# A conditioned ternary feed-forward layer: condition loaded as 32 half rows, two batches loaded one by one, fewer filler products, batch 7 scaled by two engines

### What is the reference?

```python
def _L0_cond_ref(v, q, W3, b3, W2, b2):
    q_emb = jax.nn.relu(q @ W3 + b3)
    n = v.shape[1]
    v_sum = jnp.sum(v, axis=1, keepdims=True)
    x = (n * v + v_sum) * q_emb[:, None, :]
    return jax.nn.relu(x @ W2 + b2)

def _L0_ffn_ref(x, weight, rram_variation):
    TH_X, SC_X = (0.33, 0.5)
    TH_W, SC_W = (0.2, 0.6)
    x_q = ternary_quantize(x, TH_X, SC_X)      # SC_X above TH_X, -SC_X below -TH_X, else 0
    w_q = ternary_quantize(weight, TH_W, SC_W)
    w_rram = w_q + rram_variation
    return jnp.einsum('bsd,od->bso', x_q, w_rram)

x = x + _L0_ffn_ref(_L0_cond_ref(x, cond_1024, W3, b3, W2, b2), weight, rram_variation)
```

### What was edited?

The condition is loaded by one transfer as 32 rows of 128 values instead of two of 16 rows of 256, and the weight w3 in two halves, on two queues. Batches 2 and 3 get a transfer set and a semaphore each. Of the filler products, one of 8 at the start, two of four between the products of q_ps and one of 4 behind them go. GpSimd begins its sums of w2 (`s_mix`) after the first batch's coefficients and not after the fourth's. Two of the four pieces of batch 7 are scaled by ScalarE; the first token sum no longer waits for the second one's inputs. On TensorE p4(1,1) goes ahead of project(0,0), and on VectorE finish(0,0) behind c21(1,1) and the transpose of batch 9.

```diff
--- before.py
+++ after.py
@@ -43,13 +43,12 @@
     NB = N // BLK
     HALF = NB // 2
     FQ = D // QUADS
-    CQ = C // QUADS
     OB = D // BLK
     DMA = 16
     TOK = 2 * N
     PAIRS = B // 2
     SLOTS = 3
-    WARM, WARM_2 = 8, 4
+    WARM, WARM_2 = 7, 3
     TH_X, SC_X = 0.33, 0.5
     TH_W, SC_W = 0.2, 0.6
 
@@ -59,7 +58,8 @@
     x_tiles = x_rows.rearrange("(i p) d -> p i d", p=P)
     out_tiles = out_rows.rearrange("(i p) d -> i p d", p=P)
     w2_chunks = w2.rearrange("(p j) n -> p j n", j=KD)
-    w3_chunks = w3.rearrange("(p j) n -> p j n", j=KC)
+    w3_chunks = w3.rearrange("(j p) n -> p j n", j=KC)
+    cond_rows = cond.rearrange("b (j c) -> (b j) c", j=KC)
     b2_chunks = b2.rearrange("(p j) -> p j", j=KD)
     b3_chunks = b3.rearrange("(p j) -> p j", j=KD)
     weight_split = weight.rearrange("(n t) (q f) -> q t n f", t=BLK, q=QUADS)
@@ -71,6 +71,8 @@
     TILES = 8
 
     VECTOR_SUMS = (0, 1, 2, 3, 6, 7)
+
+    XS_DONE = tuple((n + 1) * KD - (KD // 2 if n >= 7 else 0) for n in range(B))
     SCALAR_SUMS = tuple(n for n in range(B) if n not in VECTOR_SUMS)
 
     ctx = ExitStack()
@@ -103,8 +105,8 @@
         coef = sbuf("coef", [P, B, KD])
         q_scale = sbuf("q_scale", [P, B, KD])
         q_emb = sbuf("q_emb", [P, B, KD])
-        cond_in = sbuf("cond_in", [BLK, C])
-        condT = sbuf("condT", [P, KC, BLK])
+        cond_in = sbuf("cond_in", [BLK, P])
+        condT = sbuf("condT", [P, BLK])
         b2_col = sbuf("b2_col", [P, KD])
         b3_col = sbuf("b3_col", [P, KD])
         th_col = sbuf("th_col", [P, KD])
@@ -120,19 +122,21 @@
         hid_ps = [psum(f"hid_ps{m}", [P, TOK]) for m in range(4)]
         out_ps = [psum(f"out_ps{c}", [P, D]) for c in range(4)]
         q_ps = out_ps[0][:, 0:KD * B].rearrange("p (m b) -> p m b", m=KD)
+        condT_rows = condT[:].rearrange("p (b j) -> p j b", j=KC)
         COLS = (slice(0, D // 2), slice(D // 2, D))
 
         def chunk_columns(w, m):
             return w.rearrange("p (c m) -> p m c", m=KD)[:, m]
 
         s_x_first = [sem(f"first_batch_loaded{h}") for h in range(2)]
+        s_x_second = [sem(f"second_pair_loaded{b}") for b in range(2)]
         s_x_in = [sem(f"x_in_loaded{p}") for p in range(PAIRS)]
         s_x_res = [sem(f"x_res_loaded{g}") for g in range(GROUPS)]
         s_stored = [sem(f"stored{g}") for g in range(GROUPS)]
         s_cond = sem("cond_loaded")
         s_b2 = sem("b2_loaded")
         s_b3 = sem("b3_loaded")
-        s_w3 = sem("w3_loaded")
+        s_w3 = [sem(f"w3_loaded{k}") for k in range(KC)]
         s_w2 = [sem(f"w2_loaded{k}") for k in range(KD)]
         s_w = sem("weight_loaded")
         s_r = sem("rram_loaded")
@@ -197,8 +201,8 @@
                     sp.wait_ge(s_out, g * TILES + c + 1)
                     sp.dma_start(out_tiles[g * TILES + c], x_res[:, g % 2, c]).then_inc(s_stored[g], DMA)
 
-            sp.dma_start(cond_in[0:B], cond).then_inc(s_cond, DMA)
-            sp.dma_start(w3_sb[:], w3_chunks).then_inc(s_w3, DMA)
+            sp.dma_start(cond_in[:], cond_rows).then_inc(s_cond, DMA)
+            sp.dma_start(w3_sb[:, 0], w3_chunks[:, 0]).then_inc(s_w3[0], DMA)
             load_first(sp, 0, (0, 2))
             load_first(sp, 1, (0, 2))
             for k in range(KD):
@@ -206,7 +210,10 @@
             for q in (0, 2, 1, 3):
                 sp.dma_start(x_in[q * BLK:(q + 1) * BLK, 0, NB:2 * NB],
                              x_split[0, q, :, NB:2 * NB]).then_inc(s_x_in[0], DMA)
-            load_pair(1)
+            for b in range(2):
+                for q in (0, 2, 1, 3):
+                    sp.dma_start(x_in[q * BLK:(q + 1) * BLK, 1, b * NB:(b + 1) * NB],
+                                 x_split[1, q, :, b * NB:(b + 1) * NB]).then_inc(s_x_second[b], DMA)
             load_pair(2)
             for q in range(QUADS):
                 sp.dma_start(w_in[q * BLK:(q + 1) * BLK], weight_split[q]).then_inc(s_w, DMA)
@@ -250,7 +257,7 @@
             def block_of(rows, cols, j):
                 return w2_view[:, 2 * rows + j, 2 * cols:2 * cols + 2]
 
-            pool.wait_ge(s_coef, 4)
+            pool.wait_ge(s_coef, 1)
             for k in range(KD):
                 pool.wait_ge(s_w2[k], DMA)
             for j in range(2):
@@ -280,8 +287,7 @@
 
         @block.scalar
         def _(act):
-
-            act.dma_start(cond_in[B:BLK], cond).then_inc(s_cond, DMA)
+            act.dma_start(w3_sb[:, 1], w3_chunks[:, 1]).then_inc(s_w3[1], DMA)
             load_first(act, 0, (1, 3))
             load_first(act, 1, (1, 3))
             act.wait_ge(s_warm, 1)
@@ -329,6 +335,11 @@
             sum_and_scale(5)
             scale_summed(6)
             copy_p1(1, 0)
+            act.wait_ge(s_coef, len(VECTOR_SUMS))
+            for k in range(KD // 2, KD):
+                part = xT[:, 1, k, TOK + N:]
+                nc.scalar.activation(part, part, ACT.Identity, bias=coef[:, 7, k:k + 1],
+                                     scale=q_scale[:, 7, k:k + 1]).then_inc(s_xs, 1)
             copy_p1(1, 1)
             for h, cols in enumerate(COLS):
                 act.wait_ge(s_wT, h + 1)
@@ -347,7 +358,7 @@
             def transpose_batch(n):
                 s, cols = slot_of(n)
                 p, b = divmod(n, 2)
-                dve.wait_ge(s_x_in[p], DMA * QUADS)
+                dve.wait_ge(s_x_second[b] if p == 1 else s_x_in[p], DMA * QUADS)
                 if n >= 12:
 
                     dve.wait_ge(s_p[3], 2)
@@ -395,14 +406,16 @@
                 nc.vector.tensor_scalar(hid[:, 0, m, h * TOK:(h + 1) * TOK], hid_ps[m][:], b2_col[:, m:m + 1], TH_X,
                                         ALU.add, ALU.is_gt).then_inc(s_cls_hid, 1)
 
-            def token_sums_12(g):
+            def token_sum_1(g):
                 s = g % 2
-                dve.wait_ge(s_xs, KD * (7 if g == 1 else 4 * g + 3))
-                dve.wait_ge(s_xs_last, KD)
                 if g > 1:
+                    dve.wait_ge(s_xs, XS_DONE[4 * g + 3])
                     dve.wait_ge(s_p[5], 2 * (g - 1))
                 nc.vector.tensor_tensor(t_sum[:, 0], xT[:, s, 0:2, TOK:], xT[:, s, 0:2, 0:TOK],
                                         ALU.subtract).then_inc(s_tsum, 1)
+
+            def token_sum_2(g):
+                s = g % 2
                 if g > 1:
                     dve.wait_ge(s_p[6], 2 * (g - 1))
                 dve.wait_ge(s_tsum, 4 * (g - 1) + 1)
@@ -481,10 +494,9 @@
                                     w_in[:, rows].rearrange("p n (r j) -> p n j r", r=BLK)).then_inc(s_wT, 1)
 
             nc.vector.memset(warm[:], 0.0).then_inc(s_warm, 1)
-            dve.wait_ge(s_cond, 2 * DMA)
+            dve.wait_ge(s_cond, DMA)
             for q in range(QUADS):
-                nc.vector.transpose(condT[q * BLK:(q + 1) * BLK],
-                                    cond_in[:, q * CQ:(q + 1) * CQ].rearrange("p (r j) -> p j r", j=KC)
+                nc.vector.transpose(condT[q * BLK:(q + 1) * BLK], cond_in[:, q * BLK:(q + 1) * BLK]
                                     ).then_inc(s_condT, 1)
             prepare_first()
             prepare(1)
@@ -507,12 +519,16 @@
             quantize(1, 1)
             prepare(7)
             dve.wait_ge(s_coef, len(VECTOR_SUMS))
-            for k in range(KD):
+            for k in range(KD // 2):
                 part = xT[:, 1, k, TOK + N:]
                 nc.vector.tensor_scalar(part, part, q_scale[:, 7, k:k + 1], coef[:, 7, k:k + 1],
                                         ALU.mult, ALU.add).then_inc(s_xs_last, 1)
 
-            token_sums_12(1)
+            dve.wait_ge(s_xs, KD * 7)
+            dve.wait_ge(s_xs_last, KD // 2)
+            token_sum_1(1)
+            dve.wait_ge(s_xs, KD * 7 + KD // 2)
+            token_sum_2(1)
             quantize(1, 2)
             quantize(1, 3)
             token_sum_3(1)
@@ -531,9 +547,9 @@
             transpose_batch(8)
             sum_167(1, 1)
             c22(1, 1)
-            finish(0, 0)
             c21(1, 1)
             transpose_batch(9)
+            finish(0, 0)
             finish(0, 1)
             finish(0, 2)
             transpose_batch(10)
@@ -545,7 +561,8 @@
                 finish(0, c)
 
             for g in (2, 3):
-                token_sums_12(g)
+                token_sum_1(g)
+                token_sum_2(g)
                 c11(g, 0)
                 c11(g, 1)
                 token_sum_3(g)
@@ -591,14 +608,16 @@
             for _ in range(WARM):
                 nc.tensor.matmul(out_ps[3][:], warm[:, 0:P], warm[:], start=True, stop=True)
             pe.wait_ge(s_condT, QUADS)
-            pe.wait_ge(s_w3, DMA)
+            for k in range(KC):
+                pe.wait_ge(s_w3[k], DMA)
             for m in range(KD):
                 for k in range(KC):
-                    mm = nc.tensor.matmul(q_ps[:, m], chunk_columns(w3_sb[:, k], m), condT[:, k, 0:B],
+                    mm = nc.tensor.matmul(q_ps[:, m], chunk_columns(w3_sb[:, k], m), condT_rows[:, k],
```

(7 more changed lines are left out.)

### What did one profiled run look like?

How to read it: one execution, slowest core, us unless ns; L and a number is a source line. 1 busy time by engine, 2 the same in 40 slices (tenths; PEclk the granted TensorE clock), 3 DMA queues, 4 the chain that set the end, 5 groups by cost and what they waited for, 6 DMA issues and landing times.

```text
span 176.4 us, 1713 instructions
## 1 busy us (share of the span) xinstructions
PE 170.7 (97%) x560; PEld 119.1 (68%) x560; DVE 115.3 (65%) x135; ACT 60.3 (34%) x159; POOL 24.8 (14%) x24
## 2 busy tenths in 40 slices
PE   7799999999989999999999999999999999999994
PEld 2669998777645467687775655667765655768883
DVE  2257798999999987874469987446174541633433
ACT  2070462986102255989102998601100000000000
POOL 3000029999000730000000000000000000000000
PEclk9999999999999999999999999999999999999999
DMA  4999999999990199996581111121763013112334
GB/s 124 280 262 223 221 213 222 216 292 297 221 177 0 27 339 274 224 322 229 151 340 62 59 59 63 59 110 69 207 269 119 11 54 113 62 64 106 131 144 153
DMA packets 31016, 28.98 MB, mean 164 GB/s; under 512 B 1536, under 2 KB 22304, under 8 KB 31008
## 3 DMA queue, kind: packets, MB, share of 16 engines
q1 hardware_dynamic: 30336, 28.60, 62.2%
q10 hardware_dynamic: 608, 0.28, 0.7%
q0 software_dynamic: 64, 0.00, 0.0%
HBM read 20.48 MB, written 8.39 MB: 164 GB/s over the span
## 4 chain that ended last, share of the span: by engine, by line
PE 76%; DVE 14%; DMA 3%; issue 2%; POOLq 1%; POOL 1%; ACT 1%; SPq 0%; DVEq 0%
PE out_ps L687 33%; PE hid_ps L640 5%; PE hid_ps L680 5%; PE hid_ps L673 5%; DVE xT L357 5%; PE hid_ps L711 5%; PE hid_ps L716 4%; PE hid_ps L661 4%; PE hid_ps L618 4%; PE hid_ps L653 4%; PE hid_ps L625 4%; DMA w_sb<-in_L_cond_W 3%; PE out_ps L597 2%; DVE hid L395 2%; DVE x_sum L389 1%
## 5 line engine op out<-in xcount | busy, mean ns | idle before, releaser
L687 PE MATMUL out_ps<-wT_lo,hid 128*128 128x512 f32 (+1 forms) x128 | 56.8, 445 | 0.2 <-POOL wT_lo L278 0.2
L687 PE MATMUL out_ps<-wT_hi,hid 128*128 128x512 f32 (+1 forms) x128 | 49.5, 388 | 0.0
L303 ACT ACTIVATE xT<-xT,coef,q_scale 128x256 f32<-128x256 f32 x60 | 31.1, 590 | 8.4 <-DVE coef L391 8.0
L474 DVE SCALAR_TENSOR_TENSOR x_res<-out_ps,x_res 128x512 f32<-128x512 f32 x31 | 21.2, 684 | 18.7 <-PE out_ps L687 18.7
L357 DVE STREAM_TRANSPOSE xT<-x_in 128x1024 f32<-128x1024 f32 x15 | 30.7, 2055 | 3.8 <-DMA x_in<-in_x 3.8
L687 PEld LDWEIGHTS out_ps<-wT_hi,hid 128*128 128x128 f32 x128 | 24.1, 188 | 8.7 <-issue 4.3
L687 PEld LDWEIGHTS out_ps<-wT_lo,hid 128*128 128x128 f32 x128 | 24.1, 188 | 8.6 <-issue 3.1
L314 ACT ACTIVATE junk<-xT,q_emb 128x256 bf16<-128x256 f32 x40 | 19.8, 497 | 20.5 <-DVE xT L357 20.5
L721 PE MATMUL hid_ps<-xT,w_sb 128*128 128x512 f32 x32 | 13.9, 593 | 0.0
L721 PEld LDWEIGHTS hid_ps<-xT,w_sb 128*128 128x128 f32 x32 | 9.8, 309 | 3.6
L640 PE MATMUL hid_ps<-t_sum,s_mix 128*128 128x512 f32 x24 | 11.3, 595 | 0.6 <-DVE hid L395 0.6
(11 more groups left out here) (67 smaller groups left out, 172.2 us busy)
## 6 DMA issues: line engine op xcount, KB each, us to landing
x_res<-in_x SPq DMA_DIRECT2D x4, 2048.0 KB, 9.5
out<-x_res SPq DMA_DIRECT2D x31, 256.0 KB, 2.0
x_in<-in_x SPq DMA_DIRECT2D x28, 256.0 KB, 7.4
w_sb<-in_L_cond_W SPq DMA_DIRECT2D x4, 256.0 KB, 5.7
x_res<-in_L_ffn_weight SPq DMA_DIRECT2D x4, 256.0 KB, 7.5
x_res<-in_L_ffn_rram_variation SPq DMA_DIRECT2D x4, 256.0 KB, 7.3
w_sb<-in_L_cond_W SPq DMA_DIRECT2D x1, 512.0 KB, 4.6
x_in<-in_x SPq DMA_DIRECT2D x4, 128.0 KB, 6.2
```

The source lines that it names most:

```text
L303: nc.scalar.activation(part, part, ACT.Identity, bias=coef[:, n, k:k + 1], scale=q_scale[:, n, k:k + 1]).then_inc(s_xs, 1)
L474: nc.vector.scalar_tensor_tensor(x_res[:, g % 2, c], out_ps[i % 4][:], SC_X, x_res[:, g % 2, c], ALU.mult, ALU.add).then_inc(s_out, 1)
L687: mm = nc.tensor.matmul(bank[:, cols], hid[:, g % 2, k, c * P:(c + 1) * P], w[:, k, cols], start=(k == 0 and w is wT_lo), stop=(k == KD - ...
```

### How fast was the old version?

| | before |
|---|---|
| time, median of 3 | 178.41 us (178.25 to 178.79) |
| profiled execution's own time | 178.19 us |
| its span in the trace | 176.4 us |
| PE (matmul) busy | 170.7 us, 97% |
| DVE busy | 115.3 us, 65% |
| ACT busy | 60.3 us, 34% |
| POOL busy | 24.8 us, 14% |
| chain that ended last | PE 76%, DVE 14%, DMA 3% |

### What was predicted before the run?

From 63.36 us on TensorE never waits, so the end moves by as much as the project products begin sooner. 0.3 (start) + 0.7 (middle idle) + 0.1 (p4) = 1.1 us, to 177.3 us, range 176.4 to 178.7.

### Did it help?

New time over old: 0.988, so faster.

The kernel after takes 176.71 us (median of 6, 176.19 to 177.20) against 178.50 (6 runs, 178.25 to 179.16); the ratio is 0.988, 95% interval 0.985 to 0.992. The profiled executions differ by 1.37 us (176.82 against 178.19), their spans by 1.4 (175.0 against 176.4).

What follows compares the result with a forecast made beforehand.

Steps and rivals of the forecast that it cites:

- the wait ahead of the token sums: TensorE, middle: two of batch 7's four pieces leave VectorE, so most of 1.0 us idle goes; worth 0.7 us.
- an earlier start: Kernel start: batch 0's first half lands earlier, both queues carrying half of the weight ahead of it; worth 0.3 us.
- the place of p4: TensorE, middle: p4(1,1), 1.72 us, ahead of project only covers the wait for the weight's low part; worth 0.1 us.
- Batches 2 and 3 loaded one by one: Start: arriving apart saves VectorE a wait, but TensorE is busy with batches 0 and 1 until 27.95; worth nothing.
- The way to the other side: Products on batch 0: fewer fillers, four microseconds at half speed, 2 us lost, time 179.3 us; slower given 0.16.

### Why was the prediction right, and where it was not?

The cause of the gain. TensorE is the limit and was idle about 1 us between 41 and 64 us; the change removes that. With the changes of the middle alone (batch 7 scaled by two engines, GpSimd's weight sums begun early, p4(1,1) ahead of the project products) the kernel took 176.24 us, 0.990 of the kernel before; with those of the start alone (condition, split weight, fewer fillers, batches 2 and 3 one by one) 178.58 us, no different from before.

The prediction said 177.3 us, 1.1 us less, of which 0.7 would come from the wait ahead of the token sums (the sums of token halves that the half-size products work on), 0.3 from an earlier start and 0.1 from the place of p4. Measured were 176.71 us; the traces of before and after hold 1.38 us of difference, the medians 1.8. The largest term was right. That the sum came as near as it did is partly luck: of the 0.3 us for the start nothing shows in the time, and the place of p4 gave 0.35 us more than its term.

1. The wait ahead of the products on token sums was to go because two of the four pieces of batch 7 leave VectorE and make it less late: 0.7 us predicted, 0.75 in the traces. That way holds. From the end of batch 7's coefficients to the first product on token sums it takes 4.81 to 4.82 us in the four traces with all four pieces on VectorE and 4.24 in the three with two pieces where TensorE is ready in time, 0.58 us less; in the kernel after it is 4.52, since TensorE comes no sooner.

What the prediction did not price is GpSimd's earlier start. VectorE's quantization of the second weight no longer runs beside GpSimd's sums (1.23 us for 1.77), and VectorE reaches the coefficients 15.3 us after the first product on batches 2 and 3, for 16.2 to 16.3, in every trace of either kind. Only part of this 1 us comes through, because the coefficients end 0.02 us behind GpSimd's last addition, and with the early start GpSimd has to wait 0.61 to 1.20 us for the variation to land before its last four. So the coefficients end 0.63 to 1.23 us ahead of the first p2 product with the early start, and 0.37 to 0.71 without. With all four pieces put back on VectorE, and GpSimd's early start kept, 0.16 us of waiting came back, with GpSimd's start put back alone 0.31 us, with both 0.67 us. By these traces either suffices for most of the gain. By the times either put back costs 0.4 to 0.5% and both 0.9%, with intervals 0.6 to 0.7% wide; how the gain divides between them is not settled.

2. An earlier start of the products on batch 0 was to give 0.3 us, by an earlier landing of batch 0 alone. They did start 1.70 us earlier: 1.37 because ScalarE begins on batch 0 at 9.88 for 11.25 us, as the batch lands 1.38 us sooner, and 0.33 because in the kernel before TensorE was still on its last four fillers, from 10.62 us on, when the first piece was ready (11.85; the product starts at 12.32). So the fillers had a part that the prediction left out. But it gave 0.12 us in the trace and nothing in the time of the start alone. The step that failed is that the start of batch 0 moves everything behind it. In all six traces with the new start the first product on batch 1 begins 0.05 us behind ScalarE's last piece of batch 1, so batch 1 sets the pace. Its transposes begin at 14.21 to 14.54 us in five of them and at 13.57 in one, for 13.78 before and 12.72 in the kernel with the middle's changes alone, which has the old start; TensorE stops for it, 0.56 us in the kernel after, 1.21 us with the start alone. The prediction had looked at this bound for batches 2 and 3 only. The 0.12 us is itself within what executions differ by: the first product on batches 2 and 3 starts between 26.67 and 27.88 us in the eight traces.

3. p4(1,1) ahead of the first project product was to cover a wait of 0.18 us, worth 0.1. It is worth 0.45: from p7(1,1) to the last matmul it took 112.49 us before and with p4 put back, and 112.03 to 112.05 in every kernel with the new order. This is the term that was mis-sized. The bracket of 0.18 us counts from a matmul's modelled end; by starts, 61.29 plus the 1.72 us that such a product takes is 63.01, and the project product starts at 63.36, 0.35 us later. The other 0.1 us may be that p4 no longer stands between two project products; no run shows it by itself. VectorE's finish(0,0) moved together with p4 in every run.

4. Batches 2 and 3 loaded one by one were to be worth nothing, since TensorE was busy. Nothing speaks against it: they are part of the start, and the start alone gave nothing. They were not put back by themselves.

5. The way to the other side was that fewer fillers slow the products on batch 0, at a cost of up to 2 us. The slow products did come: the 32 products took 8.45 to 9.58 us in the six traces with the new start, for 8.16 before and 7.63 with the middle's changes alone. Three to nine of the first follow 0.42 us or more behind the one ahead, none and two with the old start; later ones follow 0.23 us behind. The granted clock reads 1.00 there in five of the six; with p4 put back it reads 0.50, its lower level of 1.2 GHz, from 8 to 14 us, behind fillers from 1.19 to 4.36 us and small products with two fillers among them from 4.59 us on. It read 0.54 and 0.60 from 8 to 12 us with the middle's changes alone too, where no filler is missing, and the fillers were not put back by themselves: that they are the reason is not shown. It cost nothing, since behind these products TensorE was bound by the data of batch 1: the slowest 32 reached batch 1 at 20.20 us, those of the kernel after at 19.99.

What stays open: why batch 1 lands later in most traces when the condition's weight goes over two queues (the DMA engines were busy 0.74 of the time from 6 to 8 us, 1.11 before), which wasn't tried; and why the medians of the kernels with one part put back lie 0.75 to 1.4 us above the kernel after where their traces hold 0.2 to 0.8 us. The kernel after was not timed beside them, and their intervals are 0.6 to 0.7% wide.

### What carries over to other kernels?

Work that is made ready sooner is worth only as much as the next piece of work can follow: look at the landing of the second batch before pricing the first. On an engine that never rests afterwards, take idle time from starts, and add the order of the work around it, since a bracket can hide half of it. When two engines share a way to memory, moving the slack one's work out of the busy one's way helps the busy one (here by 1 us), but what comes of it depends on the next thing that the two meet at: here the landing of a transfer left 0 to 0.6 us of it, counted from the kernel before.

### What was not expected of the hardware?

VectorE's product for batch 7's coefficients (128x4, two inputs from on-chip memory) takes 0.16 us by itself and took from 0.23 to 1.26 us here, and in all eight traces it ended 0.02 us after GpSimd's last addition to the second weight: 44.33 after 44.30 before, 43.77 after 43.75 in the kernel after, 44.44 after 44.42 with p4 put back. Never did it wait longer than one GpSimd addition, 1.26 to 1.29 us. The reduction ahead of it, 1.22 us with one input, is as long in all of them. The Trainium skill, on the page SBUF — State Buffer, section "SBUF: two separate sides", says that VectorE and GpSimd share one pair of ports as an exclusive lock that the first to start holds for its whole instruction, against VectorE's instructions in a two-port mode or with two inputs from that memory; the traces agree, with the numbers above and with the quantization's 1.77 us beside GpSimd for 1.23 alone. In the kernel before the quantization starts at 31.90, GpSimd's addition of that moment ends at 32.58, and the quantization ends 1.09 us after it, at 33.67. It has one input, so by that rule it would run in a two-port mode; that fits its 2,048 values per partition in 1.23 us, where the reduction takes 1.22 us for 1,024, and no run shows it more directly. In a profile such a wait has no bracket: the instruction looks slow.

The earlier GpSimd start gives part of its gain back in this way, in the kernels with p4 or with the start put back all of it (the coefficients end 0.63 and 0.66 us ahead of the first p2 product there, 0.64 in the kernel before). In the kernel after VectorE reaches the coefficients 1.04 us sooner (42.96 for 44.00) and has them 0.56 us sooner (43.77 for 44.33), because GpSimd now waits 0.73 us for the variation to land before its last four additions.
